# A graph kernel's first edge stage: TensorE's short products set between its long ones, and a square root set between two clears

## The chip, the cores and the metric

The kernel runs on one core of a Trainium2 chip. The metric is the time of one execution on the device, in microseconds; lower is better. The profile calls the engines PE (TensorE's matmuls), PEld (TensorE's weight loads, which overlap the matmuls), DVE (VectorE), ACT (ScalarE), POOL (GpSimd) and SP (SyncE).

## The reference, cut to what matters

Two layers are applied to 3125 nodes of 256 features, joined by 100000 edges sorted by destination. Each layer has a graph part, an attention part and a mixture of experts. The change is in the first layer: in its graph part, and in a normalization at the end of its attention part's preparation.

```python
# graph part of layer 0 (edge_attr has 64 columns)
ei = jnp.concatenate([x[src], edge_attr], axis=-1)
core = jnp.maximum(ei @ W1 + b1, 0.0) @ W2 + b2
gate = jax.nn.sigmoid(ei @ Wg + bg)
agg = jax.ops.segment_sum(gate * core, dst, num_segments=x.shape[0])
...
# attention part of layer 0: its "lam" is normalized before use
lam = jnp.einsum('bnd,bne->bde', softmax(key), value)
bn = (lam - mean) * jax.lax.rsqrt(var + BN_EPS) * gamma[None, :, None] + beta[None, :, None]
return jnp.einsum('bnd,bde->bne', query, bn)
```

## The kernel before

The opening (`stage_open`) computes rows of x @ [W1, Wg] for every node into a table in DRAM, and the small matrix lam. At its end ACT clears the array in which the edge stage sums (`c.agg`, two halves of 128x6272, L1343), then takes the square root of lam's variance (L1346); DVE needs that root to scale lam (L1472 to L1475), PE needs lam for 12 products (L1537, L1540), DVE copies their result (L1478, L1479), and then all engines meet before the edge stage begins.

The first edge stage (`stage_edges`) takes the edges 128 at a time, a tile u; there are 784 tiles, four of them to a group (196 groups), 16 to a body of the loop. Everything is written as a software pipeline: step u of an engine does a different part of several tiles. The engines run in program order and wait for each other by semaphores only. For one tile the parts are, in order:

- POOL gathers 128 table rows (L356).
- PE, `edge_part` ("attributes", the two long products of a step, 512 columns each, L367 and L368): attributes times weights into PSUM. It is done for tile u+4.
- DVE, `whole_row` (L468): PSUM plus gathered row gives Z. It is done for tile u+3.
- PE, `turn` (L375, two transposes of 128 columns): for tile u+2. It waits for `whole_row` of tile u+2 and, as its PSUM bank is reused, for `hidden_lo` of tile u (semaphores `zs_ready`, `h_ready`).
- ACT, `high` (L435), and DVE, `hidden_lo` (L481): relu of the turned half, split in a high and a low part. DVE does it for tile u+1.
- PE, `core` (six products of 256 columns, L386): for tile u. Before it ACT has put the bias into the bank (`seed`, L420).
- ACT, `gates` (L442): sigmoid.
- DVE, `message` (L506): core times gate, for tile u-1; it waits for `core_ready`, which the last of the six core products raises.
- PE, `total` ("sums", L403): two products of 64 columns that sum the messages by node, for tile u-2. The trace has two records for each of them, so four in a step.

DVE's step is `message`, `whole_row`, `hidden_lo`, in this order. Once in a group each it also has, behind these: the one-hot rows (`near_hots_of`, L498), the low part of the attributes of a later group (`attr_lo`, L474) and right behind that the addition of a finished group's sums to `c.agg` (`add_window`, L518); and four indices are copied behind one `whole_row` (L460).

The names in the profile: `big` holds Z, the gathered rows, the attributes and `c.agg`; `e_msg` the messages, `e_hT_hi` and `e_hT_lo` the two parts of the turned half, `o_stats` the statistics of lam.

Of the kernel before, what the change touches and what calls it, by code (L numbers as in the profile page):

```python
# [13 lines left out]
ALU, ACT = mybir.AluOpType, mybir.ActivationFunctionType  # L14
AX = mybir.AxisListType

NODES, D, EDGES, DE = 3125, 256, 100000, 64
# [3 lines left out]
KB = D // 128  # L21
# [3 lines left out]
SUP = 4  # L25
# [43 lines left out]
def blocks(ap):  # L69

    return ap.rearrange("(b p) n -> p b n", p=128)
# [190 lines left out]
def stage_edges(c, tag, e):  # L262
# [9 lines left out]
    SLOTS = 4  # L272
    NB = NET // BODY
    with ctx:
        def sb(name, shape, dt=F32):
            return c.sb(tag + name, shape, dt, ctx=ctx)

        base_i, src_i, rel, far_i = e.base_i, e.src_i, e.rel, e.far_i
        wb_hi, wb_lo, w2_hi, w2_lo, b2 = e.wb_hi, e.wb_lo, e.w2_hi, e.w2_lo, e.b2
# [17 lines left out]
        Z = free[:, 0:SLOTS * W].rearrange("p (j w) -> p j w", j=SLOTS)  # L297
        gate = sb("gate", [128, SLOTS, D])
        hT_hi, hT_lo = sb("hT_hi", [128, SLOTS, KB, 128], F32R), sb("hT_lo", [128, SLOTS, KB, 128], F32R)
        msg = sb("msg", [128, 2, D])  # L300
# [8 lines left out]
        sems = [{n: c.sem(f"{tag}{n}_{j}") for n in names} for j in range(2)]  # L309
# [16 lines left out]
        def at(k, u):  # L326

            k, u = k + u // BODY, u % BODY
            if isinstance(k, int) and not 0 <= k < NB:
                return None  # L330
            return k, u, k * BODY + u, k * (BODY // SUP) + u // SUP, u // SUP, u % SUP
# [28 lines left out]
        def pe_pass(pe, s, p):  # L360
            def edge_part(a):
                k, u, i, sp_, j, q = a
                if q == 0:
                    pe.wait_ge(s["attr_ready"], p * NSUP + sp_ + 3)
                pe.wait_ge(s["zs_ready"], p * NET + i + 2 * SUP - 1)
                tile = parts[:, j % 2, q * ET:(q + 1) * ET]
                pe.matmul(c.ps[u % 2], tile, wb_hi[:, :], start=True, stop=False)  # L367
                pe.matmul(c.ps[u % 2], tile, wb_lo[:, :], start=False, stop=True).then_inc(s["z_ready"], 1)  # L368

            def turn(a):  # L370
                k, u, i, sp_, j, q = a
                pe.wait_ge(s["zs_ready"], p * NET + i + 2 * SUP + 1)
                pe.wait_ge(s["h_ready"], p * NET + i + 1)
                for b in range(KB):
                    last = pe.transpose(c.ps[2 + u % 2][:, b * 128:(b + 1) * 128], Z[:, u % SLOTS, b * 128:(b + 1) * 128],  # L375
                                        c.ident[:, :])
                last.then_inc(s["z_turned"], 1)

            def core(a):
                k, u, i, sp_, j, q = a  # L380
                pe.wait_ge(s["h_ready"], p * NET + i + 3)
                pe.wait_ge(s["seeded"], p * NET + i + 1)
                for b in range(KB):
                    hi, lo = hT_hi[:, u % SLOTS, b, :], hT_lo[:, u % SLOTS, b, :]
                    for x, y in ((hi, w2_hi), (hi, w2_lo), (lo, w2_hi)):
                        last = pe.matmul(c.ps[4 + u % 2][:, 0:D], x, y[:, b, :], start=False, stop=b == KB - 1 and x is lo,  # L386
                                         skip_group_check=True)
                last.then_inc(s["core_ready"], 1)

            def total(a):  # L390
                k, u, i, sp_, j, q = a
                if s is not sems[0]:
                    pe.wait_ge(s["hot_ready"], p * NET + i + 1)
                elif q == 0:
                    pe.wait_ge(s["hot_ready"], sp_ + 1)
                pe.wait_ge(s["msg_ready"], p * NET + i + SLOTS + 1)
                if q == 0:
                    pe.wait_ge(s["added"], p * NSUP + sp_ + (1 if s is sems[0] else 2))
                _, onehot, acc = window(s, j)
                hot = onehot[:, j % 2, q, :] if s is sems[0] else onehot[:, u % 2, :]  # L400

                for b in range(KB):
                    last = pe.matmul(acc[:, b, :], msg[:, u % 2, b * 128:(b + 1) * 128], hot,  # L403
                                     start=q == 0 and (b == 0 or s is sems[1]),
                                     stop=q == SUP - 1, skip_group_check=True)
                last.then_inc(s["hot_used"], 1)

            def step(k, u):
                for ahead, part in ((2, turn), (-2, total), (0, core), (4, edge_part)):
                    a = at(k, u + ahead)  # L410
                    if a:
                        part(a)
            loop(step)(pe)

        def act_pass(act, s, p):
# [770 lines left out]
def stage_open(c, tag, e):  # L1186
# [10 lines left out]
    with ctx:  # L1197
        def sb(name, shape, dt=F32):
            return c.sb(tag + name, shape, dt, ctx=ctx)
# [24 lines left out]
        st, gb, top = sb("stats", [128, 8, KB]), sb("gb", [128, 2, KB]), sb("top", [128, KB])  # L1224
        wide_iota = c.big[:, KB * AGGW + 2 * SUP * 2 * D + 2 * ES + 2 * FAR_WIN:][:, 0:FAR_WIN]
        Z = c.big[:, KB * AGGW + 2 * SUP * 2 * D + 2 * ES + 3 * FAR_WIN:]
# [7 lines left out]
        s = {n_: c.sem(tag + n_) for n_ in names}  # L1234
# [13 lines left out]
        with nc.Block() as block:  # L1248
# [44 lines left out]
            @block.scalar  # L1293
            def _(act):
                for i, name in enumerate(("node_w0", "kv_w0")):
                    act.dma_start(w_raw[:, :, i * N:(i + 1) * N], blocks(c.i[name])).then_inc(s["w_in"], 16)
                for i, name in enumerate(("node_b0", "kv_b0")):
                    act.dma_start(bias[:, i, :], c.i[name]).then_inc(s["bias_in"], 16)
                act.dma_start(c.att[:, :, :], c.i["gat_vectors"]).then_inc(c.prep_stored, 16)
                eps = c.eps[0:TP, :]  # L1300

                def scale(t):
                    stats.normalize(act, c.C[:, t, :], c.X[:, t, :], t).then_inc(s["row_scaled"], 1)

                def keep(t):
                    act.wait_ge(s["turned"], t + 1)
                    act.activation(c.CT[:, :, t * TP:(t + 1) * TP], turned_bank(t), ACT.Copy).then_inc(s["kept"], 1)
                    if t >= CT_SLOTS:
                        act.wait_ge(s["kv_prod"], t - CT_SLOTS + 1)
                    act.activation(ct_hi[:, t % CT_SLOTS, :, :], turned_bank(t), ACT.Copy).then_inc(s["rounded"], 1)  # L1310

                act.wait_ge(c.ready, 1)
                stats.root(act, 0, eps)
                for t in range(3):
                    scale(t)
                act.wait_ge(s["w_in"], 32)
                for i in range(2):
                    for kb in range(KB):
                        act.activation(w_hi[:, kb, i * N:(i + 1) * N], w_raw[:, kb, i * N:(i + 1) * N], ACT.Copy).then_inc(s["w_high"], 1)
                stats.root(act, 1, eps)  # L1320
                keep(0)
                keep(1)
                act.wait_ge(s["w_split"], 2 * KB)
                act.dma_start(ends[:, 0, :], c.i["gat_dst"]).then_inc(s["ends_in"], 16)
                act.dma_start(ends[:, 1, :], c.i["gat_dst_rows"]).then_inc(s["ends_in"], 16)
                act.dma_start(src, c.i["gat_src"]).then_inc(s["src_in"], 16)
                for t in range(NT):
                    if t % GROUP == 0 and t and t // GROUP + 1 < NG:
                        stats.root(act, t // GROUP + 1, eps)
                    if t + 3 < NT:  # L1330
                        scale(t + 3)
                    if t + 2 < NT:
                        keep(t + 2)
                act.wait_ge(s["prepared"], 1)
                for out, made_here in ((c.gpart, at_row[:, 1, :]), (c.gnum[:, 0, :], block_of[:, 0, :]), (c.gnum[:, 1, :], at_row[:, 0, :]),
                                       (c.gnum[:, 2:4, :], halves), (c.gint[:, 0, :], src), (c.gint[:, 1, :], ends[:, 0, :])):
                    act.dma_start(out, made_here).then_inc(c.prep_stored, 16)
                for t in range(NT):
                    act.wait_ge(s["k_low"], t + 1)
                    act.activation(K[:, t, :], K[:, t, :], ACT.Exp).then_inc(s["k_exp"], 1)  # L1340
                act.wait_ge(s["summed"], 1)
                for b in range(KB):
                    act.activation(c.agg[:, b, :], c.ones[:, 0:1].broadcast_to([128, AGGW]), ACT.Copy, scale=0.0).then_inc(  # L1343
                        s["zeroed"], 1)
                act.wait_ge(s["var_ready"], 1)
                act.activation(st[:, 2, :], st[:, 1, :], ACT.Sqrt).then_inc(s["std_ready"], 1)  # L1346

            @block.vector
            def _(dve):
# [1684 lines left out]
```

## Time and profile before

| | |
|---|---|
| median of 3 runs | 4391.63 us (4391.6 to 4391.65) |
| profiled execution | 4392.12 us, span 4390.3 us |
| PE busy | 3843.7 us (88%) |
| DVE busy | 3021.7 us (69%) |
| ACT busy | 2103.4 us (48%) |
| POOL busy | 2184.2 us (50%) |

The first edge stage runs from about 150 us to about 1600 us of the span. Matmuls are pipelined, so a record of PE lasts longer than it holds the array: what a product costs in a full stream is the distance from its start to the next one's.

### The profile page before, as it was taken

The numbers are of one execution on the slowest core, as the hardware profiler recorded it, in microseconds if no ns is written. First come the engines' busy times: TensorE is split into PE (matmuls) and PEld (weight loads), VectorE is DVE, ScalarE is ACT, GpSimd is POOL, SyncE is SP. The second block draws the span as 40 slices with busy tenths as digits, with TensorE's granted clock in tenths as the row PEclk, the third lists the DMA queues.
The fourth block names the chain that finished last, engine by engine and source line by source line (L and its number), as shares of the span: only waits on it lengthen the run. The fifth ranks groups of instructions, "written<-read, shape, count | busy, mean of one in ns | idle before, by whom it ended". The sixth has DMA issues, their size and how long they took to land. (4 is left out here: it accounts for less than half of the span.)

```text
span 4390.3 us, 88254 instructions
## 1 busy us (share of the span) xinstructions
PE 3843.7 (88%) x23733; PEld 3446.2 (78%) x23733; DVE 3021.7 (69%) x7131; ACT 2103.4 (48%) x4683; POOL 2184.2 (50%) x2102
## 2 busy tenths in 40 slices
PE   7899999999999996997998777777776799999983
PEld 6799999999999985996887666666666688888872
DVE  7699999999999987555333223333322599999997
ACT  3466666666666645775222000000000498989971
POOL 0355555555555521000001777777776387777881
PEclk9899999999999997998999566666655699999996
DMA  4466666666666630002444333333333223333225
GB/s 136 134 177 178 176 177 176 177 177 177 175 177 178 173 103 17 19 14 97 150 152 147 105 104 105 104 104 104 105 105 90 52 65 70 65 73 70 59 48 123
DMA packets 226996, 509.07 MB, mean 116 GB/s; under 512 B 51805, under 2 KB 94299, under 8 KB 220426
## 3 DMA queue, kind: packets, MB, share of 16 engines
q0 software_dynamic: 116736, 313.66, 25.5%
q1 hardware_dynamic: 106389, 187.30, 15.2%
q10 hardware_dynamic: 3679, 5.79, 0.4%
q8 instruction: 91, 1.49, 0.1%
q14 instruction: 101, 0.83, 0.1%
HBM read 434.08 MB, written 72.49 MB: 115 GB/s over the span
## 5 line engine op out<-in xcount | busy, mean ns | idle before, releaser
L685 POOL DMA_INDIRECT big<-table,e_idx x784 | 746.5, 952 | 889.1 <-DVE e_idx L721 650.6
L356 POOL DMA_INDIRECT big<-table,e_idx x784 | 767.1, 978 | 825.1 <-DVE e_idx L460 359.1
L703 PE MATMUL psum<-e_near_hot,big 128*128 128x64 f32 x3136 | 604.5, 373 | 276.1 <-issue 203.3
L703 PEld LDWEIGHTS psum<-e_near_hot,big 128*128 128x128 f32 x3136 | 582.5, 285 | 309.8 <-issue 241.3
L2183 POOL DMA_INDIRECT g_S<-gsrc,g_idx x512 | 652.5, 1274 | 199.6 <-issue 163.0
L435 ACT ACTIVATE e_hT_hi<-psum 128x256 fp32r<-128x256 f32 x784 | 301.2, 384 | 551.6 <-PE psum L375 551.2
L468 DVE TENSOR_TENSOR big<-psum,big 128x512 f32<-128x512 f32 x784 | 539.8, 689 | 36.5 <-PE psum L375 24.7
L748 DVE TENSOR_TENSOR big<-big,psum 128x128 f32 x196 | 56.6, 289 | 661.4 <-PE psum L703 565.5
L386 PE MATMUL psum<-e_w_hi,e_hT_hi 128*128 128x256 f32 x1568 | 507.0, 323 | 0.4 <-ACT psum L420 0.4
L386 PE MATMUL psum<-e_w_hi,e_hT_lo 128*128 128x256 f32 x1568 | 442.4, 282 | 0.0
L386 PE MATMUL psum<-e_w_lo,e_hT_hi 128*128 128x256 f32 x1568 | 438.4, 280 | 0.0
L403 PE MATMUL psum<-e_near_hot,e_msg 128*128 128x64 f32 x3136 | 436.5, 262 | 0.2 <-DVE e_msg L506 0.2
L2733 PE MATMUL psum<-g_hot,g_spread 128*100 128x314 f32 x2048 | 386.7, 325 | 47.3 <-DVE g_spread L2570 37.6
L403 PEld LDWEIGHTS psum<-e_near_hot,e_msg 128*128 128x128 f32 x3136 | 411.6, 191 | 0.3 <-DVE e_msg L506 0.3
L223 ACT ACTIVATE e_t_low<-e_t_low 128x626 f32<-128x626 f32 (+1 forms) x10 | 7.3, 725 | 780.0 <-DVE e_t_low L232 780.0
L506 DVE TENSOR_TENSOR e_msg<-psum,e_gate 128x256 f32<-128x256 f32 x784 | 331.5, 423 | 58.8 <-ACT e_gate L442 33.4
L2733 PEld LDWEIGHTS psum<-g_hot,g_spread 128*100 128x100 f32 x2048 | 299.6, 167 | 79.4 <-issue 63.4
L481 DVE SCALAR_TENSOR_TENSOR e_hT_lo<-psum,e_hT_hi 128x256 fp32r<-128x256 f32 x784 | 326.1, 416 | 0.0
L442 ACT ACTIVATE e_gate<-big 128x256 f32<-128x256 f32 x784 | 318.6, 406 | 0.0
L367 PE MATMUL psum<-e_wb_hi,e_attr_parts 128*128 128x512 f32 x784 | 312.4, 398 | 2.3 <-DVE e_attr_parts L474 2.3
L368 PE MATMUL psum<-e_wb_lo,e_attr_parts 128*128 128x512 f32 x784 | 311.2, 397 | 0.0
L375 PEld LDWEIGHTS psum<-ident,big 128*128 128x128 f32 x1568 | 208.4, 140 | 128.0 <-issue 21.2
(393 smaller groups left out, 9063.6 us busy)
## 6 DMA issues: line engine op xcount, KB each, us to landing
big<-in_attr_t SPq DMA_DIRECT2D x392, 128.0 KB
g_rest<-gpart SPq DMA_DIRECT2D x128, 256.0 KB
big<-table,e_idx POOLq DMA_INDIRECT x1568, 3.3
table<-C SPq DMA_DIRECT2D x26, 896.0 KB
table<-n_rows SPq DMA_DIRECT2D x24, 896.0 KB
experts<-g_region SPq DMA_DIRECT2D x15, 560.0 KB
g_S<-gsrc,g_idx POOLq DMA_INDIRECT x512
table<-big SPq DMA_DIRECT2D x25, 224.0 KB
```

What stands on the lines that cost most here:

```text
L356: pool.indirect_dma_start(G[:, j % 2, q, :], None, table, bass.IndirectOffsetOnAxis(idx[:, j, q:q + 1], 0)).then_inc(s[f"G_in{j % 2}{q}"], 16)
L367: pe.matmul(c.ps[u % 2], tile, wb_hi[:, :], start=True, stop=False)
L386: last = pe.matmul(c.ps[4 + u % 2][:, 0:D], x, y[:, b, :], start=False, stop=b == KB - 1 and x is lo, skip_group_check=True)
L403: last = pe.matmul(acc[:, b, :], msg[:, u % 2, b * 128:(b + 1) * 128], hot, start=q == 0 and (b == 0 or s is sems[1]), stop=q == SUP - 1, ...
L442: act.activation(gate[:, u % SLOTS, :], Z[:, u % SLOTS, D:2 * D], ACT.Sigmoid).then_inc(s["gate_ready"], 1)
L468: dve.tensor_tensor(Z[:, u % SLOTS, :], c.ps[u % 2], G[:, j % 2, q, :], ALU.add).then_inc(s["zs_ready"], 1)
L481: dve.scalar_tensor_tensor(out=hT_lo[:, u % SLOTS, :, :].rearrange("p b n -> p (b n)"), in0=c.ps[2 + u % 2][:, 0:KB * 128], scalar=0.0, in ...
L506: dve.tensor_tensor(msg[:, u % 2, :], c.ps[4 + u % 2][:, 0:D], gate[:, u % SLOTS, :], ALU.mult).then_inc(s["msg_ready"], 1)
L685: pool.indirect_dma_start(G[:, j % n, q, :], None, c.table1, bass.IndirectOffsetOnAxis(idx[:, j, q:q + 1], 0)).then_inc(s[f"G_in{j % n}"], 16)
L703: last = pe.matmul(acc[:, b, :], G[:, j % n, q, b * 128:(b + 1) * 128], onehot[:, q, :], start=q == 0 and (b == 0 or s is sems[1]), stop=q ...
L2183: pool.indirect_dma_start(S[:, j, q, :], None, c.gsrc, bass.IndirectOffsetOnAxis(idx[:, j, 0, q:q + 1], 0)).then_inc(w_in[j], 16)
L2733: last = pe.matmul(sums[half], spread[:, j, 2 * u + p, half * CLASSES // 2:(half + 1) * CLASSES // 2, :].rearrange("p k c -> p (k c)"), ho ...
```

## The change

In PE's step of the edge stage, the order was: two transposes, the sums, the six core products, the two attribute products. Now each part is a generator that gives out one product at a time (and issues its waits ahead of its first product), and the step draws from them in turn: transpose, attribute product, transpose, attribute product, then sum, core, sum, core, and the other four core products. DVE, ACT, POOL and SP have the same program in this stage as before. In the opening, ACT takes the square root after the first of the two clears.

```diff
             def step(k, u):
-                for ahead, part in ((2, turn), (-2, total), (0, core), (4, edge_part)):
-                    a = at(k, u + ahead)
-                    if a:
-                        part(a)
+                turns, edges, sums, cores = (part(at(k, u + ahead)) if at(k, u + ahead) else iter(())
+                                             for ahead, part in ((2, turn), (4, edge_part), (-2, total), (0, core)))
+                for short, long in ((turns, edges), (sums, cores)):
+                    for b in range(KB):
+                        next(short, None)
+                        next(long, None)
+                for _ in cores:
+                    pass
...
                 for b in range(KB):
                     act.activation(c.agg[:, b, :], c.ones[:, 0:1].broadcast_to([128, AGGW]), ACT.Copy, scale=0.0).then_inc(
                         s["zeroed"], 1)
-                act.wait_ge(s["var_ready"], 1)
-                act.activation(st[:, 2, :], st[:, 1, :], ACT.Sqrt).then_inc(s["std_ready"], 1)
+                    if b == 0:
+                        act.wait_ge(s["var_ready"], 1)
+                        act.activation(st[:, 2, :], st[:, 1, :], ACT.Sqrt).then_inc(s["std_ready"], 1)
```

In `edge_part`, `turn`, `core` and `total` each product is now yielded, for example:

```diff
-                        last = pe.matmul(c.ps[4 + u % 2][:, 0:D], x, y[:, b, :], start=False, stop=b == KB - 1 and x is lo,
-                                         skip_group_check=True)
-                last.then_inc(s["core_ready"], 1)
+                        final = b == KB - 1 and x is lo
+                        part = pe.matmul(c.ps[4 + u % 2][:, 0:D], x, y[:, b, :], start=False, stop=final, skip_group_check=True)
+                        yield part.then_inc(s["core_ready"], 1) if final else part
```

PE's program for one step in the middle of the edge stage, before; in square brackets stand the semaphores for which an instruction waits:

```order
L375 MATMUL psum<-ident,big 128x128 [waits e0_h_ready_0,e0_zs_ready_0]
L375 MATMUL psum<-ident,big 128x128
L403 MATMUL psum<-e_near_hot,e_msg 128x64 [waits e0_msg_ready_0]
L403 MATMUL psum<-e_near_hot,e_msg 128x64
L386 MATMUL psum<-e_w_hi,e_hT_hi 128x256 [waits e0_seeded_0,e0_h_ready_0]
L386 MATMUL psum<-e_w_lo,e_hT_hi 128x256
L386 MATMUL psum<-e_w_hi,e_hT_lo 128x256
L386 MATMUL psum<-e_w_hi,e_hT_hi 128x256
L386 MATMUL psum<-e_w_lo,e_hT_hi 128x256
L386 MATMUL psum<-e_w_hi,e_hT_lo 128x256
L367 MATMUL psum<-e_wb_hi,e_attr_parts 128x512 [waits e0_zs_ready_0]
L368 MATMUL psum<-e_wb_lo,e_attr_parts 128x512
```

The same step now (core products are on L387, since lines moved):

```order
L375 MATMUL psum<-ident,big 128x128 [waits e0_h_ready_0,e0_zs_ready_0]
L367 MATMUL psum<-e_wb_hi,e_attr_parts 128x512 [waits e0_zs_ready_0]
L375 MATMUL psum<-ident,big 128x128
L368 MATMUL psum<-e_wb_lo,e_attr_parts 128x512
L403 MATMUL psum<-e_near_hot,e_msg 128x64 [waits e0_msg_ready_0]
L387 MATMUL psum<-e_w_hi,e_hT_hi 128x256 [waits e0_seeded_0,e0_h_ready_0]
L403 MATMUL psum<-e_near_hot,e_msg 128x64
L387 MATMUL psum<-e_w_lo,e_hT_hi 128x256
L387 MATMUL psum<-e_w_hi,e_hT_lo 128x256
L387 MATMUL psum<-e_w_hi,e_hT_hi 128x256
L387 MATMUL psum<-e_w_lo,e_hT_hi 128x256
L387 MATMUL psum<-e_w_hi,e_hT_lo 128x256
```

The two attribute products stood last in the step and stand second and fourth; the last core product, which raises `core_ready`, stood tenth and now stands last.

ACT's program at the end of the opening, before:

```order
L1340 ACTIVATE big<-big 125x256 x25
L1343 ACTIVATE big<-ones 128x6272 x2
L1346 ACT_TABLE_LOAD
L1346 ACTIVATE o_stats<-o_stats 128x2
L1248 UNCONDITIONAL_BRANCH
```

And now:

```order
L1344 ACTIVATE big<-big 125x256 x25
L1347 ACTIVATE big<-ones 128x6272
L1351 ACT_TABLE_LOAD
L1351 ACTIVATE o_stats<-o_stats 128x2
L1347 ACTIVATE big<-ones 128x6272
L1252 UNCONDITIONAL_BRANCH
```

The table load and the root moved ahead of the second clear; no table load was added.

## Rows read from the trace of the kernel before

**Rows 1.** The windows view: the middle of the edge stage

```profile
core 0: us, PE busy (x) PEld busy (x) DVE busy (x) ACT busy (x) POOL busy (x), PEclk, DMA share, GB/s
300.00:1400.00 1100.00, 1100.00 (x8299) 1005.19 (x8297) 1021.40 (x2372) 681.31 (x1927) 579.51 (x593) 1.00 0.61 177
```

**Rows 2.** The timeline of PE, one step: start us, us, then the instruction

```profile
607.56 0.38 PE L375 MATMUL psum<-ident,big 128*128 128x128 f32 x2
607.78 0.56 PE L403 MATMUL psum<-e_near_hot,e_msg 128*128 128x64 f32 x4
608.14 0.37 PE L386 MATMUL psum<-e_w_hi,e_hT_hi 128*128 128x256 f32 x1
...
608.82 0.28 PE L386 MATMUL psum<-e_w_hi,e_hT_lo 128*128 128x256 f32 x1
608.94 0.40 PE L367 MATMUL psum<-e_wb_hi,e_attr_parts 128*128 128x512 f32 x1
609.17 0.40 PE L368 MATMUL psum<-e_wb_lo,e_attr_parts 128*128 128x512 f32 x1
609.41 0.38 PE L375 MATMUL psum<-ident,big 128*128 128x128 f32 x2
```

**Rows 3.** The timeline of PE's weight loads in the same step

```profile
607.33 0.38 PEld L375 LDWEIGHTS psum<-ident,big 128*128 128x128 f32 x2
607.67 0.52 PEld L403 LDWEIGHTS psum<-e_near_hot,e_msg 128*128 128x128 f32 x4
608.11 0.19 PEld L386 LDWEIGHTS psum<-e_w_hi,e_hT_hi 128*128 128x128 f32 x1
608.23 0.19 PEld L386 LDWEIGHTS psum<-e_w_lo,e_hT_hi 128*128 128x128 f32 x1
608.35 0.19 PEld L386 LDWEIGHTS psum<-e_w_hi,e_hT_lo 128*128 128x128 f32 x1
```

**Rows 4.** The timeline of DVE over the two steps that hold most work

```profile
609.19 0.42 DVE L506 TENSOR_TENSOR e_msg<-psum,e_gate 128x256 f32<-128x256 f32 x1 [0.32 <-ACT e_gate L442]
609.61 0.69 DVE L468 TENSOR_TENSOR big<-psum,big 128x512 f32<-128x512 f32 x1
610.22 0.41 DVE L481 SCALAR_TENSOR_TENSOR e_hT_lo<-psum,e_hT_hi 128x256 fp32r<-128x256 f32 x1
610.66 0.69 DVE L474 TENSOR_TENSOR e_attr_parts<-big,e_attr_parts 64x512 fp32r<-64x512 f32 x1
611.38 0.29 DVE L518 TENSOR_TENSOR big<-big,psum 128x128 f32 x1
611.59 0.42 DVE L506 TENSOR_TENSOR e_msg<-psum,e_gate 128x256 f32<-128x256 f32 x1
611.92 0.68 DVE L468 TENSOR_TENSOR big<-psum,big 128x512 f32<-128x512 f32 x1
612.52 0.41 DVE L481 SCALAR_TENSOR_TENSOR e_hT_lo<-psum,e_hT_hi 128x256 fp32r<-128x256 f32 x1
612.89 0.42 DVE L506 TENSOR_TENSOR e_msg<-psum,e_gate 128x256 f32<-128x256 f32 x1
```

**Rows 5.** The timeline where DVE is late and PE waits for it

```profile
605.18 0.41 DVE L481 SCALAR_TENSOR_TENSOR e_hT_lo<-psum,e_hT_hi 128x256 fp32r<-128x256 f32 x1
605.65 0.20 PEld L375 LDWEIGHTS psum<-ident,big 128*128 128x128 f32 x2 [0.31 <-DVE e_hT_lo L481]
605.65 0.44 PE L375 MATMUL psum<-ident,big 128*128 128x128 f32 x2
```

**Rows 6.** The timeline of the opening's end

```profile
128.13 10.75 ACT L1343 ACTIVATE big<-ones 128x6272 f32<-128x6272 f32 x2 [17.66 <-PE psum L1528]
132.22 0.17 DVE L1466 TENSOR_SCALAR o_stats<-o_stats 128x2 f32<-128x2 f32 x1
138.90 1.28 ACT L1346 ACT_TABLE_LOAD   x1
140.50 0.17 DVE L1472 RECIPROCAL o_stats<-o_stats 128x2 f32<-128x2 f32 x1 [7.58 <-ACT o_stats L1346]
147.80 0.42 DVE L1479 COPY mix_c<-psum 125x256 f32<-125x256 f32 x1
```

More of the change, by code:

```diff
@@ L366, in edge_part @@
                 tile = parts[:, j % 2, q * ET:(q + 1) * ET]
-                pe.matmul(c.ps[u % 2], tile, wb_hi[:, :], start=True, stop=False)
-                pe.matmul(c.ps[u % 2], tile, wb_lo[:, :], start=False, stop=True).then_inc(s["z_ready"], 1)
+                yield pe.matmul(c.ps[u % 2], tile, wb_hi[:, :], start=True, stop=False)
+                yield pe.matmul(c.ps[u % 2], tile, wb_lo[:, :], start=False, stop=True).then_inc(s["z_ready"], 1)
             def turn(a):
@@ L374, in turn @@
                 for b in range(KB):
-                    last = pe.transpose(c.ps[2 + u % 2][:, b * 128:(b + 1) * 128], Z[:, u % SLOTS, b * 128:(b + 1) * 128],
-                                        c.ident[:, :])
-                last.then_inc(s["z_turned"], 1)
+                    turned = pe.transpose(c.ps[2 + u % 2][:, b * 128:(b + 1) * 128], Z[:, u % SLOTS, b * 128:(b + 1) * 128],
+                                          c.ident[:, :])
+                    yield turned.then_inc(s["z_turned"], 1) if b == KB - 1 else turned
             def core(a):
@@ L402, in total @@
                 for b in range(KB):
[L403 to L406, printed above, removed]
+                    summed = pe.matmul(acc[:, b, :], msg[:, u % 2, b * 128:(b + 1) * 128], hot,
+                                       start=q == 0 and (b == 0 or s is sems[1]),
+                                       stop=q == SUP - 1, skip_group_check=True)
+                    yield summed.then_inc(s["hot_used"], 1) if b == KB - 1 else summed
             def step(k, u):
-                for ahead, part in ((2, turn), (-2, total), (0, core), (4, edge_part)):
-                    a = at(k, u + ahead)
-                    if a:
-                        part(a)
+                turns, edges, sums, cores = (part(at(k, u + ahead)) if at(k, u + ahead) else iter(())
[6 more added lines that the diff above has]
+                    pass
             loop(step)(pe)
```

## The prediction

> **What bounds the kernel now.** I read the windows of the edge stage first. In 1100 us of it PE is busy in all of them, at the full clock, with 8299 products, 14 to a step; so 593 steps went by, 1.856 us each [rows 1]. DVE is busy for 1021 us of the same 1100 [rows 1]: PE is the bound, and DVE follows with little air. What the change is worth therefore hangs on two questions: does PE's own stream get shorter in the new order, and does DVE still keep up when the things that it waits for come at other places of the step.
>
> For PE's stream I read one step in its timeline: it starts at 607.56 and the next at 609.41, 1.85 us with no hole [rows 2]. The two transposes take 0.22 (0.11 each, 607.56 to 607.78), each attribute product 0.235 (608.94 to 609.41 for both), and from the first sum at 607.78 to the attributes at 608.94 there are 1.16 us for four sum records and six core products. The first core product has 0.37 us where the others have 0.28, so it was recorded 0.09 before it could stream: it began at 608.23. The six take 0.71 (0.12 each) and the four sum records 0.45 (0.11 each) [rows 2].
>
> Then why does a sum of 64 columns cost as much as a transpose of 128? The weight loads say it. The four loads of the sums span 0.52 us where one load lasts 0.19 (the length of the core's loads), so they start 0.11 apart [rows 3]. A weight load holds its path for 0.11 us, and the next product cannot begin before it is in. And only one load is made ahead: the two loads of the transposes span 0.38, from 607.33 (the start of the attribute product that precedes) to 607.71. Two such loads of about 0.14 back to back would have ended by 607.61; the second was made only when the first transpose began, at 607.56, though PE had been streaming one long product for 0.23 us [rows 2, 3]. So from a product to the next it takes the longer of two times: the stream of the first, or 0.11 for the load of the second.
>
> For DVE I read the timeline of its two fullest steps. A step of PE starts at 609.41 [rows 2]. `message` had been made at 609.19, `whole_row` starts at 609.61, `hidden_lo` at 610.22, `attr_lo` 610.66, `add_window` 611.38, then the next step's `message` 611.59, `whole_row` 611.92, `hidden_lo` 612.52, done at 612.93 [rows 4]. What started this chain is `whole_row`, which waited for the second attribute product: that ends at 609.17 + 0.40 = 609.57 and `whole_row` starts 0.04 later [rows 2, 4]. `message` waits for the last core product (608.82 + 0.28 = 609.10) and starts 0.09 after it, so 0.22 before the PE step begins; it isn't in the way [rows 2, 4]. (The row puts this wait down to the gate, a semaphore that the same instruction also waits for.)
>
> The deadline: PE's transposes wait for `hidden_lo`. Where that was late it ended at 605.59, and the pair of transposes lasted until 606.09; a pair lasts 0.38 otherwise, so they really began at 605.71, 0.12 after it [rows 2, 5]. In the step above, the PE step two further on is due at 609.41 + 3.70 = 613.11, and `hidden_lo` plus 0.12 is 613.05: in time by 0.06 [rows 2, 4]. That is all the air there is.
>
> **PE's stream in the new order.** I take every transition as the longer of stream and load. Before: two transposes 0.22, four sum records 0.45, six core 0.71, two attributes 0.47: 1.85. After: transpose 0.11, attribute 0.235, transpose 0.11, attribute 0.235, sum (two records) 0.225, core 0.12, sum 0.225, core 0.12, four core 0.47: 1.85 again. No pair of neighbours has both a load and a stream to hide that weren't hidden before: each sum record is still followed by a load longer than its stream, the other half of the sum or a core product's. Rounding in the transposes (0.109 of stream against 0.11 of load) may cost 0.005: I take X = 1.855 us.
>
> The Trainium skill (TensorE: Matmul & The Clock Gate, "Step-by-step: what each phase is for") says that weight loads are pulled ahead of running products through a reorder window of 64 entries. If that meant many loads ahead, the new order would hide the sums' loads under the long products, which is what this change would need; the rows above show a single load ahead. What it would give is the first rival below.
>
> **DVE in the new order.** The attributes are now ready early in the step before, so `whole_row` never waits for them. But the last core product is last in PE's step: it starts 0.12 before the next step and ends 0.28 after its start, so at 0.16 of the next step. `message` starts 0.09 later, at 0.25 [rows 2, 4]. It is first in DVE's step, and `whole_row` and `hidden_lo` stand in DVE's queue behind it. `whole_row` follows `message` by 0.33 where neither waits (611.59 to 611.92) [rows 4]; its own waits are read only after `message` is released, and I add 0.02 for that: 0.60 of the step, against 0.20 now (609.61 - 609.41). DVE's chain is set 0.40 later in every step.
>
> In a step without extra work this does no harm: `hidden_lo` starts at 0.60 + 0.61 = 1.21, ends at 1.62 and PE could go on at 1.74, before 1.855. The indices (0.16 us, partly overlapped, I take 0.07) still fit, and so do the one-hot rows, 0.43 behind `hidden_lo`, before the next `message` can start at 1.855 + 0.25.
>
> In the step with `attr_lo` and `add_window` it does harm. From `message` on, by the distances of rows 4: 0.35 to `whole_row`, 0.61, 0.44, 0.72, 0.21 to the next `message`, 0.33, 0.60, and 0.41 to the end of `hidden_lo`: 3.67 us. It ends at 0.25 + 3.67 = 3.92, PE goes on at 3.92 + 0.12 = 4.04, and was due at 2 x 1.855 = 3.71. PE stands still for 0.33 us. In the following step DVE is ahead again, since PE itself is late, so the debt doesn't add up from group to group. What is queued behind the stopped transpose is the whole of PE's step.
>
> A group of four steps then takes 4.04 + 2 x 1.855 = 7.75 us against 4 x 1.856 = 7.42 now: +0.33 for each of some 195 groups, **+64 us**. The turns of the loop cost little on either side; what the trace pays for them now (1.856 against 1.85) is in the 7.42, and I take none for after, as the late DVE covers it.
>
> **The opening.** Two clears take 10.75 us together, 5.37 each. The variance is ready at 132.39, before the first clear ends at about 133.5, and the table load and root follow the second clear at 138.90 [rows 6]. Set between the clears they come about **5.3 us** earlier, and with them all that follows to the end of the opening (147.80 + 0.42), since DVE waits 7.58 us for the root alone [rows 6]. The second clear then runs from about 135.1 to 140.5 beside DVE and PE; the chain would end at 142.9, so it stays hidden. It would show only if the opening's end moved under 140.5. Gain: 5.3 us.
>
> **The sum.** The profiled execution took 4392.12 us, 0.5 above the median of the runs, so the same to 0.01%. 4392.1 + 64 - 5.3 = 4450.8; I say 4450.
>
> **The rivals.**
> Loads hidden (ends on the other side). If more than one load could be made ahead, each sum record would cost its stream alone. A transpose of 128 columns streams in 0.11, so 64 columns need about 0.055: four records save 0.22, X = 1.63. Then a group is 4.04 + 2 x 1.63 = 7.30 by DVE's chain: -0.12 x 195 = -23, less 5.3: 4363. Against it: the second transpose's load, which had all the time to come early and didn't [rows 3]. If only one record of each sum gained (X = 1.745), a group is 7.53, +0.11 x 195 = +21 - 5: 4408. It decides at X = 1.705: below it the kernel is faster. Chance 0.11 for the full, 0.09 for the half.
>
> DVE not late. If `message` can be made earlier, or DVE's instructions close up by 0.33 us when they are all ready, PE is never held: +0.005 x 784 = +4, -5: 4391, no change. Against it: 611.38 to 612.52 is already DVE without a wait [rows 4]. Chance 0.08.
>
> More late than that. The register instructions ahead of some `whole_row`s, hidden now, could put them 0.1 to 0.2 later where DVE has just been released, so that plain steps miss their time too (they have 0.11, the one with indices 0.04). Once in four groups 0.2 us, or 0.05 in each: +10; twice that: 4470. It belongs to the same mechanism, and widens the range upwards.
>
> **How the numbers follow.** DVE late as worked out or somewhat more: 0.70, of which about all lies in 4425 to 4475. Half of the loads hidden: 0.09. Those are the slower cases, 0.79. No change: 0.08, and a little from the half case's low end. Faster: the full case, 0.11, and 0.01 from others. Less than 0.2% (8.8 us) I take as what a measurement here can't tell from no change. The range from 4400 to 4476 leaves out the full case, the unchanged one and little else.
>
> **What the profile of the changed kernel would show.** In the middle of the edge stage PE should no longer be busy all the time: a stop of some 0.3 us once in four steps, ended by `hidden_lo`, before the first transpose. The other three steps should take 1.85 or 1.86; if they take 1.63 to 1.75, my reading of the weight loads is wrong. `message` should start 0.25 after PE's step begins, `whole_row` 0.6. The opening's root should stand at about 134.9 and the edge stage begin 5.3 us earlier. The prediction fails if the stops aren't there, or if the short products cost less beside long ones.

## The result, and the profile after

The changed kernel takes 4478.55 us (median of 4 runs, 4473.26 to 4484.34) against 4391.64 us: ratio 1.0198, 95% interval 1.0180 to 1.0215. It is slower by 87 us; the forecast was +58 (4450, range 4400 to 4476), so the sign and the mechanism came as forecast and the size was too small, outside the range by 2.6 us. The profiled execution has a span of 4471.4 us.

The page of the changed kernel, span and busy times of the engines:

```profile
span 4471.4 us, 88254 instructions
## 1 busy us (share of the span) xinstructions
PE 3902.9 (87%) x23733; PEld 3489.7 (78%) x23733; DVE 2993.1 (67%) x7131; ACT 2105.1 (47%) x4683; POOL 2186.0 (49%) x2102
```

The windows view of the changed kernel, in the stretch of [rows 1]:

```profile
300.00:1400.00 1100.00, 1078.06 (x7806) 977.38 (x7805) 940.33 (x2229) 642.40 (x1812) 546.22 (x558) 1.00 0.58 166
```

7806 products are 557.6 steps, 1.973 us each against 1.856 [rows 1]; PE is no longer busy throughout, and the clock is full in both. Over 784 steps that is 0.117 x 784 = 92 us, and the opening gives some 6 back: the whole result. What DVE waited for turned round too: before, it sat idle for 42.0 us ahead of `message` and for 27.5 ahead of `whole_row`; now it sits idle for 151.1 us ahead of `message` (L510), 147.0 of them for the core products (L387), and never ahead of `whole_row` (L472). The lines view of both kernels, same stretch; the last columns are the idle time before the instruction and what ended it. Before:

```profile
L468 DVE TENSOR_TENSOR big<-psum,big 128x512 f32<-128x512 f32 x593 | 408.3, 689 | 27.5 <-PE psum L375 18.7 <-issue 0.9 <-PE psum L368 0.8
L506 DVE TENSOR_TENSOR e_msg<-psum,e_gate 128x256 f32<-128x256 f32 x594 | 251.1, 423 | 42.0 <-ACT e_gate L442 24.8
```

Now:

```profile
L472 DVE TENSOR_TENSOR big<-psum,big 128x512 f32<-128x512 f32 x557 | 380.6, 683 | 0.0
L510 DVE TENSOR_TENSOR e_msg<-psum,e_gate 128x256 f32<-128x256 f32 x557 | 235.8, 423 | 151.1 <-PE psum L387 147.0
```

The chain of [rows 4] in the changed kernel, from its timeline of DVE. PE's step begins at 505.50 here:

```profile
505.75 0.42 DVE L510 TENSOR_TENSOR e_msg<-psum,e_gate 128x256 f32<-128x256 f32 x1 [0.31 <-PE psum L387]
506.10 0.68 DVE L472 TENSOR_TENSOR big<-psum,big 128x512 f32<-128x512 f32 x1
506.69 0.41 DVE L485 SCALAR_TENSOR_TENSOR e_hT_lo<-psum,e_hT_hi 128x256 fp32r<-128x256 f32 x1
507.14 0.69 DVE L478 TENSOR_TENSOR e_attr_parts<-big,e_attr_parts 64x512 fp32r<-64x512 f32 x1
507.86 0.29 DVE L522 TENSOR_TENSOR big<-big,psum 128x128 f32 x1
508.07 0.42 DVE L510 TENSOR_TENSOR e_msg<-psum,e_gate 128x256 f32<-128x256 f32 x1
508.40 0.68 DVE L472 TENSOR_TENSOR big<-psum,big 128x512 f32<-128x512 f32 x1
509.00 0.42 DVE L485 SCALAR_TENSOR_TENSOR e_hT_lo<-psum,e_hT_hi 128x256 fp32r<-128x256 f32 x1
```

`message` is released 0.25 us into the step, `whole_row` follows at 0.60, and from `message` to the end of `hidden_lo` (509.42) it is 3.67 us: the numbers of the prediction, to 0.01. PE and its weight loads around that end, from the timelines of each:

```profile
505.50 0.32 PE L375 MATMUL psum<-ident,big 128*128 128x128 f32 x1
...
507.40 0.27 PE L375 MATMUL psum<-ident,big 128*128 128x128 f32 x1
...
509.12 0.28 PE L387 MATMUL psum<-e_w_hi,e_hT_lo 128*128 128x256 f32 x1
509.47 0.33 PE L375 MATMUL psum<-ident,big 128*128 128x128 f32 x1
509.66 0.48 PE L367 MATMUL psum<-e_wb_hi,e_attr_parts 128*128 128x512 f32 x1
509.97 0.27 PE L375 MATMUL psum<-ident,big 128*128 128x128 f32 x1
...
511.47 0.27 PE L375 MATMUL psum<-ident,big 128*128 128x128 f32 x1
```

```profile
507.40 0.19 PEld L367 LDWEIGHTS psum<-e_wb_hi,e_attr_parts 128*128 128x128 f32 x1
...
509.47 0.14 PEld L375 LDWEIGHTS psum<-ident,big 128*128 128x128 f32 x1 [0.28 <-DVE e_hT_lo L485]
509.63 0.19 PEld L367 LDWEIGHTS psum<-e_wb_hi,e_attr_parts 128*128 128x128 f32 x1
```

The last core product began at 509.12, so the transpose was due at 509.24; it really began at 509.53 (0.33 long where 0.27 is usual, which I read as a record that starts 0.06 early). That is a stop of 0.29 us, where I had 0.33. It is the shortest of the four groups in a body of the loop, though: the four measure 0.29 to 0.46 and 0.36 on average (the table under "Attribute waits first"). And there is a loss that I hadn't: the load for the first attribute product starts at 509.63, 0.16 after the transpose's, where in a step without a stop it comes with the transpose's start (507.40 for both, in the step before). The second transpose is recorded at 509.97, so with 0.235 for the attribute product that one began at 509.74, 0.21 after the transpose and not 0.11; and the step took 1.94 (509.53 to 511.47).

### The profile page after: what moved, and what is told of

The parts are those of the page before. It is cut to its first block and busy times, and to the rows that moved or that the text cites. A ratio compares the mean times of both kernels' runs of the same rounds, so it can differ in the third digit from the quotient of the medians.

```text
span 4471.4 us, 88254 instructions
## 1 busy us (share of the span) xinstructions
PE 3902.9 (87%) x23733; PEld 3489.7 (78%) x23733; DVE 2993.1 (67%) x7131; ACT 2105.1 (47%) x4683; POOL 2186.0 (49%) x2102
## 5 line engine op out<-in xcount | busy, mean ns | idle before, releaser
L439 ACT ACTIVATE e_hT_hi<-psum 128x256 fp32r<-128x256 f32 x784 | 300.6, 383 | 622.9 <-PE psum L375 622.9
L403 PEld LDWEIGHTS psum<-e_near_hot,e_msg 128*128 128x128 f32 x3136 | 540.5, 190 | 33.1 <-DVE e_msg L510 0.3
L472 DVE TENSOR_TENSOR big<-psum,big 128x512 f32<-128x512 f32 x784 | 535.7, 683 | 1.6 <-PE psum L368 1.6
L403 PE MATMUL psum<-e_near_hot,e_msg 128*128 128x64 f32 x3136 | 516.9, 246 | 0.2 <-DVE e_msg L510 0.2
L387 PE MATMUL psum<-e_w_hi,e_hT_hi 128*128 128x256 f32 x1568 | 506.5, 323 | 0.0
L387 PE MATMUL psum<-e_w_lo,e_hT_hi 128*128 128x256 f32 x1568 | 503.0, 321 | 0.0
L510 DVE TENSOR_TENSOR e_msg<-psum,e_gate 128x256 f32<-128x256 f32 x784 | 331.9, 423 | 214.0 <-PE psum L387 206.3
L375 PE MATMUL psum<-ident,big 128*128 128x128 f32 x1568 | 439.3, 280 | 33.0 <-DVE e_hT_lo L485 23.7
L387 PE MATMUL psum<-e_w_hi,e_hT_lo 128*128 128x256 f32 x1568 | 438.7, 280 | 0.0
L367 PE MATMUL psum<-e_wb_hi,e_attr_parts 128*128 128x512 f32 x784 | 378.1, 482 | 2.1 <-DVE e_attr_parts L478 2.1
L368 PE MATMUL psum<-e_wb_lo,e_attr_parts 128*128 128x512 f32 x784 | 375.7, 479 | 0.0
```

Of the source, the lines that this page charges most:

```text
L367: yield pe.matmul(c.ps[u % 2], tile, wb_hi[:, :], start=True, stop=False)
L368: yield pe.matmul(c.ps[u % 2], tile, wb_lo[:, :], start=False, stop=True).then_inc(s["z_ready"], 1)
L375: turned = pe.transpose(c.ps[2 + u % 2][:, b * 128:(b + 1) * 128], Z[:, u % SLOTS, b * 128:(b + 1) * 128], c.ident[:, :])
L387: part = pe.matmul(c.ps[4 + u % 2][:, 0:D], x, y[:, b, :], start=False, stop=final, skip_group_check=True)
L403: summed = pe.matmul(acc[:, b, :], msg[:, u % 2, b * 128:(b + 1) * 128], hot, start=q == 0 and (b == 0 or s is sems[1]), stop=q == SUP - 1 ...
L472: dve.tensor_tensor(Z[:, u % SLOTS, :], c.ps[u % 2], G[:, j % 2, q, :], ALU.add).then_inc(s["zs_ready"], 1)
```

## The experiments

Steps are worked out as above, from the number of products between 300 and 1400 us.

**Opening alone.** The kernel before with only the root's new place.

> The kernel before, with only the square root put between the two clears. My reading: the root moves 5.3 to 6 us earlier and everything behind it follows, so about 4386 us (-6). The rival (the opening's end is held by the second clear or by the meeting of the engines): 4391 to 4392.

4389.1 us (10 runs), ratio 0.9984 (0.9975 to 0.9994): 7 us by the ratio, 2.5 by the medians. The timeline of this kernel shows the size better:

```profile
127.97 5.43 ACT L1343 ACTIVATE big<-ones 128x6272 f32<-128x6272 f32 x1 [17.58 <-PE psum L1529]
...
133.41 1.28 ACT L1347 ACT_TABLE_LOAD   x1
134.71 0.20 ACT L1347 ACTIVATE o_stats<-o_stats 128x2 f32<-128x2 f32 x1
134.82 5.41 ACT L1343 ACTIVATE big<-ones 128x6272 f32<-128x6272 f32 x1
...
141.53 0.42 DVE L1480 COPY mix_c<-psum 125x256 f32<-125x256 f32 x1
```

The last copy stands at 141.53 instead of 147.80 [rows 6], 6.3 us earlier, and 6.1 us earlier if both are counted from the start of the first clear (127.97 here, 128.13 before). The second clear ends at 140.23, ahead of the copy, so it is hidden. The gain is there, and somewhat more than the 5.3 us of the prediction.

**Sums among the core products, nothing else.** The attributes stay last, the core ends early.

In words, PE's step was: transposes, sums, core, attributes, each part whole. In this kernel it is: transposes; sum, core, sum, core, then the other four core products; attributes.

> The kernel before, with only the two sums set between the first core products (transposes, sum, core, sum, core, four core, attributes last); the core products still end 0.3 us before the step does. My reading of the weight loads (one load ahead, 0.11 us each): PE's step stays 1.85 us and the time 4390 to 4394. The rival, that loads hide under the long products: each of four sum records saves up to 0.055 us, a step of 1.63 to 1.75 us where DVE allows it, and 4300 to 4370 us.

4388.1 us, ratio 0.9994 (0.9984 to 1.0004). A step is 1.851 us against 1.856, where the rival needed 1.63 to 1.75. The loads of the sums did not hide under the core products; the rival is out.

**Attributes early, no alternation.**

```diff
-                for ahead, part in ((2, turn), (-2, total), (0, core), (4, edge_part)):
+                for ahead, part in ((2, turn), (4, edge_part), (-2, total), (0, core)):
```

> The kernel before, with no alternation at all, only the order of whole parts changed: transposes, attributes, sums, core last. If the loss comes from the place of the last core product (message is released 0.25 us into the next step and heads DVE's queue), this kernel loses as much or nearly: 4450 to 4485 us, with PE stopped once in four steps before the transposes. If the alternation itself costs (more switches between products, waits scattered in PE's queue), it takes about 4392 us.

4465.87 us, ratio 1.0164 (1.0148 to 1.0181), 1.950 us a step. This kernel has the old opening. So most of the loss, 74 of some 92 us in the edge stage, comes with the order of the parts alone. The alternation adds the rest, 0.023 us a step or 18 us, although it shortens a step without stops (below).

**Message last.** The changed kernel, one line of DVE's step changed.

```diff
-                for ahead, part in ((-1, message), (3, whole_row), (1, hidden_lo)):
+                for ahead, part in ((3, whole_row), (1, hidden_lo), (-1, message)):
```

> The changed kernel, with DVE's step in the order whole_row, hidden_lo, message. If the loss comes from message standing first in DVE's queue and waiting for the last core product, the stops of PE vanish, a step is 1.85 us throughout and the time is 4383 to 4390 us. If DVE is simply short of time in the full steps, or PE's own stream got longer, it stays above 4440 us.

4375.14 us, ratio 0.9955 (0.9938 to 0.9971): faster than both kernels, and than the 4383 to 4390 that I had expected. PE is busy all the time again, 1.843 us a step where I had 1.85. The windows view of this kernel, same stretch:

```profile
300.00:1400.00 1100.00, 1100.00 (x8357) 1033.39 (x8356) 1019.34 (x2388) 687.78 (x1939) 587.28 (x597) 1.00 0.61 178
```

DVE is busy for about as long as before (1019 us against 1021 [rows 1]) and holds nothing up. It was not short of time; it stood waiting at the head of its queue.

**The same with PE's parts whole.** Transposes, attributes, sums, core; message last; root between the clears.

> Message last in DVE's step, the root between the clears, but PE's parts whole (transposes, attributes, sums, core). Beside the kernel with message last and alternation (4375 us, PE step 1.844 us) it tells what alternation itself is worth when DVE holds nothing up: by my reading of the loads next to nothing, 4373 to 4381 us; if alternation is what made the step 1.844, this one has 1.850 to 1.856 and takes 4380 to 4386 us.

4381.86 us, ratio 0.9974 (0.9964 to 0.9983), 1.848 us a step. Against 1.843 that leaves 0.005 us a step, 4 us in all, as what alternation itself gives when DVE is out of the way. The medians differ by 7 us; their ranges touch (4370.61 to 4377.98, 4375.1 to 4386.82), and the 95% intervals of the two ratios overlap, so I go by the steps. The result lies between the two cases of the expectation and decides for neither.

**Addition of the sums one DVE step later.**

```diff
-                a = at(k, u - 3)
+                a = at(k, u - 4)
                 if a and a[5] == SUP - 1:
                     add_window(a)
```

(and one more step at the end of the loop)

> The changed kernel with the addition of a group's sums one DVE step later, so that the fullest step holds 0.21 us less. If the stop is DVE's debt of that step, each of 195 stops gets 0.2 us shorter: 4430 to 4445 us. If the stop doesn't hang on how full that step is, it stays near 4478 us.

4441.02 us, ratio 1.0112 (1.0096 to 1.0129), 1.925 us a step: 38 us less than the changed kernel, 0.19 us for each group where 0.21 was expected. The stop is the debt of the fullest step, and shrinks with it.

**Attribute waits first.**

```diff
                 tile = parts[:, j % 2, q * ET:(q + 1) * ET]
+                yield
                 yield pe.matmul(c.ps[u % 2], tile, wb_hi[:, :], start=True, stop=False)
...
+                next(edges, None)
                 for short, long in ((turns, edges), (sums, cores)):
```

> The changed kernel with the waits of the attribute products issued ahead of the transposes' own, no product moved. In the changed kernel's trace the first attribute load comes 0.16 us after a stopped transpose instead of at once, since PE's queue works through two more waits only after the stop. If that is a part of the loss, about 0.1 us goes in each of 195 groups: 4455 to 4462 us. If not, 4478 us.

4444.99 us, ratio 1.0120 (1.0103 to 1.0137), 1.939 us a step. No product moved, and 34 us went by the medians, 27 by the steps ((1.973 - 1.939) x 784); I had expected 17 to 24. The loads after a stop in this kernel's timeline:

```profile
504.20 0.14 PEld L376 LDWEIGHTS psum<-ident,big 128*128 128x128 f32 x1 [0.27 <-DVE e_hT_lo L487]
504.21 0.25 PEld L368 LDWEIGHTS psum<-e_wb_hi,e_attr_parts 128*128 128x128 f32 x1
504.40 0.14 PEld L376 LDWEIGHTS psum<-ident,big 128*128 128x128 f32 x1
```

The attribute load now comes 0.01 after the transpose's instead of 0.16. (Two waits stand there in the stopped step, since the stop always falls on the first tile of a group: `attr_ready` and `zs_ready`.) A group takes 4 x 1.939 = 7.76 us, beside the 7.75 of the prediction.

Where in a group the time goes can be read off PE's timeline step by step, from the true start of one first transpose to the next (the end of its record less 0.27 us). The means between 300 and 1400 us, in us:

| | step before | step that ends in the stop | step behind the stop | next step | group of four |
|---|---|---|---|---|---|
| forecast | 1.855 | 2.185 | 1.855 | 1.855 | 7.75 |
| changed kernel | 1.85 | 2.20 | 1.98 | 1.87 | 7.90 |
| attribute waits first | 1.85 | 2.20 | 1.84 | 1.87 | 7.76 |
| attributes early, no alternation | 1.85 | 2.20 | 1.88 | 1.87 | 7.80 |
| addition one step later | 1.85 | 2.00 | 1.99 | 1.87 | 7.70 |

So the step with the stop is the same in the first three kernels, 0.36 us longer than a step of 1.84, and only the later addition shortens it, by 0.20. What the waits cost is all in the step behind the stop: 0.14 us in the changed kernel, nothing with the waits ahead. Had one of the two semaphores come late, the stop would have grown with the waits ahead of it, and it did not. With whole parts, where the second transpose stands between the stopped one and the waits, 0.04 of it is left. The difference to the changed kernel, 0.10 us a group or some 19 us in all, is what the alternation adds in this place, and that accounts for the 18 us above.

**Core pair first.** Sum, core, sum, core, four core, then transpose, attribute, transpose, attribute.

```diff
-                for short, long in ((turns, edges), (sums, cores)):
+                for short, long in ((sums, cores), (turns, edges)):
```

(and the rest of a pair's long ones are taken before the next pair)

> The changed kernel with its two alternating pairs in the other order within a step: sum, core, sum, core, four core, then transpose, attribute, transpose, attribute. The alternation is the same, but the core products end well before the step does. If the place of the last core product makes the loss, no stop is left and the time is 4375 to 4390 us. If alternating transposes with attributes makes a stop by itself, it stays above 4410 us.

4872.49 us, ratio 1.1097 (1.1078 to 1.1115), 2.48 us a step. My expectation was far off. The timeline of this kernel:

```profile
609.99 0.48 PE L368 MATMUL psum<-e_wb_lo,e_attr_parts 128*128 128x512 f32 x1
610.27 0.38 ACT L439 ACTIVATE e_hT_hi<-psum 128x256 fp32r<-128x256 f32 x1 [0.96 <-PE psum L375]
610.31 0.33 PE L403 MATMUL psum<-e_near_hot,e_msg 128*128 128x64 f32 x2
610.55 0.38 ACT L424 ACTIVATE psum<-e_b 128x256 f32<-128x256 f32 x1
611.08 0.35 PE L387 MATMUL psum<-e_w_hi,e_hT_hi 128*128 128x256 f32 x1 [0.44 <-ACT psum L424]
```

PE's first core product waits for the bias (L424), which stands in ACT's queue behind the relu (L439), which waits for the transposes, now near the end of PE's step. It is the same fault on another engine.

**Core pair first, seed first.** In ACT's step `seed` stands ahead of `high`.

> The kernel with the core pair ahead of the transposes' pair took 4872 us: its trace shows each step's first core product waiting for the bias (seed), which stands in ACT's queue behind the relu, which waits for the transposes at the end of PE's step. Here seed stands first in ACT's step. If that queue place was the cause, the 0.6 us a step vanish, and as the core products end early DVE has air: 4370 to 4385 us. If setting the core first costs by another way, it stays far above 4400 us.

4384.67 us, ratio 0.9987 (0.9977 to 0.9996), 1.859 us a step. 488 us are gone by moving one instruction ahead of another in ACT's queue, so the queue place was the cause. The step isn't shorter than before, though: of the sixteen steps of a body thirteen take 1.84 or 1.85, two 1.89 and one 2.01, which makes up the difference to 1.843. In the longest, the load of the first core product starts 0.05 after the end of `hidden_lo` (608.03 + 0.42), for which it waits: it comes 0.27 after the start of the sum product, where in the step before it came 0.12 after it (606.49, 606.37). From its timelines:

```profile
608.03 0.42 DVE L484 SCALAR_TENSOR_TENSOR e_hT_lo<-psum,e_hT_hi 128x256 fp32r<-128x256 f32 x1
608.23 0.33 PE L403 MATMUL psum<-e_near_hot,e_msg 128*128 128x64 f32 x2
608.50 0.19 PEld L387 LDWEIGHTS psum<-e_w_hi,e_hT_hi 128*128 128x128 f32 x1
```

**Old PE order, message last.** The kernel before, root between the clears, DVE's step as in the fastest kernel.

> The kernel before with the root between the clears and message last in DVE's step; PE's order is the old one. It tells what the order of DVE's step gives without the change on PE. By my reading it saves at most the lateness that the trace of before has at the loop's turns (1.856 against 1.849 us a step, 5 us in all) besides the opening's 5 to 6: 4378 to 4387 us. If message last is itself the source of the 4375 us, this one reaches 4375 too.

4433.59 us, ratio 1.0103 (1.0086 to 1.0120), 1.918 us a step. I had expected 4378 to 4387; the expectation counted no new wait of DVE in this order. The timeline of DVE and ACT in this kernel:

```profile
609.34 0.69 DVE L468 TENSOR_TENSOR big<-psum,big 128x512 f32<-128x512 f32 x1 [0.57 <-PE psum L375]
...
610.01 0.42 DVE L481 SCALAR_TENSOR_TENSOR e_hT_lo<-psum,e_hT_hi 128x256 fp32r<-128x256 f32 x1
...
610.35 0.42 DVE L506 TENSOR_TENSOR e_msg<-psum,e_gate 128x256 f32<-128x256 f32 x1
...
610.80 0.39 ACT L420 ACTIVATE psum<-e_b 128x256 f32<-128x256 f32 x1 [1.13 <-DVE e_msg L506]
```

With the attributes last on PE it is `whole_row` that waits at the head of DVE's queue: between 300 and 1400 us DVE sits idle ahead of it for 79.6 us until the attributes and for 47.6 us until the transposes, as in the row shown. `message` is late behind it, and ACT's `seed` (L420) waits for `message`: ACT sits idle 420.4 us for that, where before it sat idle 417.0 us for the transposes, ahead of the relu. So `seed` now holds the relu behind itself. How the loss divides between these waits no run tells. The four combinations of PE's and DVE's order took 4389 (both old, new opening), 4434, 4478 and 4375 us (both new): each order of PE has its own good order of DVE.

## Why the prediction was wrong in size, point by point

- **PE's own stream stays at 1.855 us.** Nearly right. Where nothing stops PE, whole parts in the new order take 1.848 and alternating ones 1.843. The rule "the longer of stream and load, one load ahead" fits the steps without a stop of all the orders tried, 1.84 to 1.86; no step fell to the 1.63 to 1.75 of more loads ahead, and the sums among the core products brought 0.005 us a step. What the Trainium skill says of weight loads pulled ahead (TensorE: Matmul & The Clock Gate, "Step-by-step: what each phase is for") holds for one load here.
- **Message is released at 0.25 us and heads DVE's queue.** Right, and shown: putting it last in the queue took the whole loss away. The Trainium skill calls ACT's and DVE's queues strict FIFO (TensorE: Matmul & The Clock Gate, "Architectural detail: the array is 16× 32×32, not 1× 128×128"); three kernels here behave so, two of them against my expectations.
- **PE stops for 0.33 us in every fourth step.** Right. By the table the two steps up to PE's release take 1.85 + 2.20 = 4.05 us on average, where the prediction had 4.04; against a step of 1.84 the stop is 0.36, and it shrinks by 0.20 when the fullest step holds 0.21 less.
- **The term that was left out.** "What is queued behind the stopped transpose is the whole of PE's step" was said, but not costed: I let PE go on at full pace from the moment of release, and put the step behind the stop at 1.855 us; the signs at the end of the prediction say the same ("the other three steps should take 1.85 or 1.86"). This is the step that failed: that step takes 1.98. In the changed order the attribute products' waits stand right behind the stopped transpose in PE's queue. My reading is that while PE streams they are read ahead of time and cost nothing, and after a stop one by one, with the array idle. What the runs show is that with these waits ahead of the stop the step behind it falls to 1.84 and nothing else changes: 0.14 us for each of some 195 groups, 27 us in all, which is the miss but for 2 us: +87 measured, +58 forecast.
- **The loop's turns and the indices.** I took none for them. The four stops in a body differ (0.31, 0.29, 0.46 and 0.39 us), and what makes two of them longer wasn't looked into. Small errors also cancel: the stop and the next step are 0.03 us longer than forecast, the two steps that nothing holds 0.02 shorter, and so a group without the waits' cost takes 7.76 us against 7.75. That it agrees to 0.01 is luck in this part.
- **The opening: 5.3 us.** Counted from the start of the first clear, the table load came 5.3 us earlier, as forecast, and the last copy 6.2 us in the changed kernel and 6.1 in the opening alone. Most of the rest is PE's clock: the last four of the twelve products took 1.03 us in the changed kernel and 1.74 before. In the changed kernel the granted clock was 0.50 (1.2 GHz) from 136 to 139 us and 0.92 on average from 139.0 to 140.4, where these four stand; before it was 0.50 from 142 to 146 us and 0.64 from 146 to 147. PE had been idle ahead of the twelve products in both, for 8.2 and for 13.5 us. I had carried the products over with their old durations.
- **The range.** It allowed 10 to 20 us upwards for waits read late, on DVE. The same kind of cost on PE, behind the stop, was not in it.

Still open: what makes `hidden_lo` late in the longest step of core first, seed first, whether the two of 1.89 have the same cause, and why the stops of a body differ. None of it was tried.

## What to carry to other kernels

When products are moved within a step of a software pipeline, list for each engine that waits for one of them what stands behind that wait in its queue: the first in a queue should be what becomes ready first, and a new order on one engine asks for a new order on the others. Here the same change made the kernel 2.0% slower with DVE's old order and, with one line of DVE's program moved as well, 0.4% faster than before (16 us, of which 6 are the opening's).

A stop can cost more than its length: waits that cost nothing while the engine streams were paid for behind the stop (0.14 us beside a stop of 0.36 here), so they belong ahead of the place that can stop.

Moving short products between long ones to hide weight loads pays only if the trace shows more than one load made ahead; here it brought 0.005 us a step.

## What the runs showed of the hardware

- From one weight load of 128 columns to the next it takes about 0.11 us at best, behind an fp32 load (sum to sum, 0.111 in median in the kernel before) as behind an fp32r one (second attribute product to sum, 0.109 in the kernel with message last), and one is made ahead. A product of 64 fp32 columns costs that, twice, in each of the orders tried: where nothing stops PE a step keeps its 1.84 to 1.86 us.
- After a stop of PE, two waits ahead of a load put it 0.16 us after the released one (changed kernel); with the same waits ahead of the stop it was 0.01 (attribute waits first).
- A late product is recorded longer (0.33 for 0.27, 0.37 for 0.28). The surplus fits the time from its record's start until it could stream: the transpose recorded at 509.47 then begins at 509.53, 0.11 after `hidden_lo` ended (509.42), and the one in [rows 5] 0.12 after.
